# Products of the identity with itself in TensorE's waits, in the openings of three stages

**Trace summary.** How to read it: one execution, slowest core, us unless ns; L and a number is a source line. 1 busy time by engine, 2 the same in 40 slices (tenths; PEclk the granted TensorE clock), 3 DMA queues, 4 the chain that set the end, 5 groups by cost and what they waited for, 6 DMA issues and landing times. The chain is left out here.

```text
span 1699.6 us, 32210 instructions
## 1 busy us (share of the span) xinstructions
PE 1524.0 (90%) x10815; PEld 1389.8 (82%) x10816; DVE 1171.6 (69%) x2224; ACT 988.0 (58%) x1777; POOL 413.7 (24%) x583
## 2 busy tenths in 40 slices
PE   5982999946999999999999999999999999848997
PEld 5772999945899888889898889898989988728996
DVE  4887555548786786786787677678677688585553
ACT  5542222215778678677677767767867857562221
POOL 4131566650102111210200310300300210013443
PEclk9985999977999999999999999999999999968999
DMA  9212111156101101000010110010110111091221
GB/s 269 71 48 82 47 56 56 56 114 159 45 11 39 45 11 39 27 30 11 29 54 11 31 45 20 30 45 18 32 45 11 39 49 38 22 297 48 62 59 29
DMA packets 61935, 94.82 MB, mean 56 GB/s; under 512 B 15645, under 2 KB 46512, under 8 KB 61423
## 3 DMA queue, kind: packets, MB, share of 16 engines
q1 hardware_dynamic: 52606, 72.92, 14.8%
q0 software_dynamic: 9200, 20.21, 4.1%
HBM read 72.58 MB, written 21.06 MB: 55 GB/s over the span
## 5 line engine op out<-in xcount | busy, mean ns | idle before, releaser
L2746 DVE TENSOR_REDUCE a_nmx<-a_M 125x1 f32<-125x752 f32 x256 | 240.7, 940 | 128.9 <-PE a_M L2215 128.0
L2565 ACT ACTIVATE a_Phi<-a_S 125x756 fp32r<-125x756 f32 x288 | 231.1, 802 | 155.6 <-PE a_O L2338 145.9
L2871 DVE TENSOR_TENSOR a_Plo<-a_PT,a_Phi 125x756 fp32r<-125x756 f32 x288 | 281.2, 976 | 52.4 <-ACT a_PT L2565 51.6
L2565 ACT ACTIVATE a_PT<-a_S 125x756 f32<-125x756 f32 x288 | 229.8, 798 | 0.0
L1973 POOL TENSOR_TENSOR a_qlo<-a_work,a_qhi 127x750 fp32r<-127x750 f32 x48 | 79.3, 1660 | 575.7 <-PE a_S L2319 496.8
L2319 PE MATMUL a_S<-a_qhi,a_khi 128*125 128x378 f32 x576 | 155.2, 350 | 12.3 <-issue 6.4
L2331 PE MATMUL a_O<-a_Phi,a_vhi 125*128 125x378 f32 x576 | 150.2, 342 | 1.3 <-ACT a_PT L2565 1.3
L2338 PE MATMUL a_O<-a_Plo,a_vhi 125*128 125x378 f32 x576 | 147.4, 337 | 1.0 <-DVE a_Plo L2871 0.9
L2319 PE MATMUL a_S<-a_qlo,a_khi 128*125 128x378 f32 x576 | 146.9, 336 | 0.0
L2319 PE MATMUL a_S<-a_qhi,a_klo 128*125 128x378 f32 x576 | 146.6, 336 | 0.0
L2334 PE MATMUL a_O<-a_Phi,a_vlo 125*64 125x378 f32 x576 | 146.4, 335 | 0.0
(11 more groups left out here) (455 smaller groups left out, 3071.5 us busy)
## 6 DMA issues: line engine op xcount, KB each, us to landing
a_qhi<-a_rdens SPq DMA_DIRECT2D x48, 187.5 KB, 3.3
a_wkv<-a_w4k SPq DMA_DIRECT2D x8, 768.0 KB, 5.1
a_wq<-a_w4q SPq DMA_DIRECT2D x8, 768.0 KB, 6.7
a_wkv<-a_w4v SPq DMA_DIRECT2D x8, 768.0 KB, 5.6
m_w<-in_m_w SPq DMA_DIRECT2D x8, 576.0 KB, 9.5
m_X<-m_xn SPq DMA_DIRECT2D x8, 504.0 KB
m_w<-in_m_w SPq DMA_DIRECT2D x8, 384.0 KB, 9.3
m_w_ahead<-in_m_w SPq DMA_DIRECT2D x8, 384.0 KB, 7.6
```

Of the source, the lines that this page charges most:

```text
L2565: last = nc.scalar.activation(to[:, wd % 2, :].rearrange("p (a l) -> p a l", a=2), psS[wd % 2][0:P, :, 0:HP], ACT.Exp, scale=SCALE)
L2746: v.tensor_reduce(nmx[:, u % 2, c:c + 1], bank[0:P, :, 0:376], AX.XY, ALU.max, negate=True).then_inc(sg["max_ready"], 1)
L2871: v.tensor_tensor(Plo[:, wd % 2, :], PT[:, wd % 2, :], Phi[:, wd % 2, :].bitcast(F32), ALU.subtract).then_inc(sg["exp_rest"], 1)
```

**Timings so far.**

| | before |
|---|---|
| median of 3 runs | 1706.04 us (1701.09 to 1706.54) |
| the profiled execution's own time | 1701.42 us |
| its span | 1699.6 us |
| TensorE (PE) busy | 1524.0 us, 90% |
| VectorE (DVE) busy | 1171.6 us, 69% |
| ScalarE (ACT) busy | 988.0 us, 58% |
| mean granted TensorE clock | 0.949 |

**Reference program.**

```python
h = token_mixer(x)
h = h + linear_attention(layernorm(h))
h = h + gated_experts(layernorm(h))        # top 2 of 8: silu(x @ gate) * (x @ up) @ down
h = h + attention(layernorm(h))            # 12 heads, relative rows and columns
h = h + experts(layernorm(h))              # top 1 of 8: gelu(x @ W1 + b1) @ W2 + b2
```

**Patch.** TensorE's stream gets products of the 128 x 128 identity with itself, into a PSUM bank that nothing reads at that time (a new bank `spare` in the gated mixture, a half of `psH` in the last stage, halves of `psO` and `psM` in the attention). They stand in program order in front of the instructions that wait: before the tiles, the rank, the list and its later batches, the gathered tokens and (last stage) the shares; and at six places of the attention, the last before its final projection. Their counts are fixed numbers. No wait is added to or taken from any engine.

```diff
+        spare = ctx.enter_context(nc.psum_tensor(f"{name}_spare", [128, 512], F32)) if cfg.gated else psH[:, 1]
...
+            def keep_running(n):
+
+                for _ in range(n):
+                    nc.tensor.matmul(spare[:, 0:128], ident[:], ident[:], start=True, stop=True)
+
+            ahead_of = dict(zip(("tiles", "rank", "list", "sums", "gather", "second", "shares"),
+                                (16, 26, 60, 3, 28, 12, 0) if cfg.gated else (6, 18, 44, 3, 26, 8, 12)))
...
+            keep_running(ahead_of["tiles"])
             for g in range(NT // GROUP):
                 turn_tiles(g)
...
+            keep_running(ahead_of["rank"])
             pe.wait_ge(s_m, 1)
...
+            keep_running(ahead_of["list"])
             pe.wait_ge(s_who, 1)
             for k in range(top):
                 for t in range(NT):
                     if t % LANES == 0:
+                        if k or t:
+                            keep_running(ahead_of["sums"])
                         pe.wait_ge(s_b, (k * NT + t) // LANES + 1)
...
             for j in range(2):
+                keep_running(ahead_of["second" if j else "gather"])
                 pe.wait_ge(s_in[j], 16)
...
             if not cfg.gated:
+                keep_running(ahead_of["shares"])
                 probabilities()
...
+            def keep_running(n, bank):
+
+                for _ in range(n):
+                    nc.tensor.matmul(bank[:, 0:128], ident[:], ident[:], start=True, stop=True)
...
                 for m, (side, runs) in enumerate(TABLE_SETS):
+                    if m == 4:
+                        keep_running(idle, psO[:, 1])
                     bank_free(m)
...
                 if last_batch:
                     value_tables(i, 1)
+                    keep_running(10, psM[:, 1])
                     boundary((i, 1), None)
...
+            keep_running(52, psO[:, 1])
             turn_tokens(0, 0)
             turn_tokens(0, 1)
+            keep_running(14, psO[:, 1])
             waiter(pe, 0)("columns_ready", 1)
             turn_tokens(0, 2)
+            keep_running(7, psO[:, 1])
             for n in range(4):
+                if n == 2:
+                    keep_running(16, psO[:, 1])
                 keys_part(0, 0, n)
...
-            query_tables(None, 0, 0, False)
+            query_tables(None, 0, 0, False, 12)
             boundary(None, (0, 0))
```

More of the change, by code:

```diff
@@ L2170, in token_values, with query_tables @@
                 last.then_inc(sg["v_product"], 1)
-            def query_tables(old, i, half, turned=True):
+            def query_tables(old, i, half, turned=True, idle=0):
                 wait = waiter(pe, i)
```

**Effect.** Run time stayed within half a per cent, down by 0.29%.

| | before | after |
|---|---|---|
| first timing, median | 1706.04 us (3 runs) | |
| timed together, median of 20 runs each | 1701.72 us (1699.6 to 1713.39) | 1699.24 us (1691.78 to 1704.49) |
| ratio after / before | | 0.9971 (95% interval 0.9957 to 0.9985) |
| span of the profiled execution | 1699.6 us | 1693.7 us |
| its own time | 1701.42 us | 1695.47 us |

The account below looks back on a forecast made before the run. The prediction took the openings to be bound by cross-engine chains, mostly VectorE and DMA, with TensorE waiting at clock 0.50. Gains of about 10.5 us, less 1.5 for late starts, left 9: 1697 us, range 1689 to 1704.

Parts of the forecast that it names:

- It takes nothing off VectorE or the DMA; only TensorE's own links shorten.: Whole kernel: time comes back only where another engine waits for TensorE, a little under half of such a link.
- After the gather 2.5 us come back.: Gated opening, after the gather: 2.81 busy us at clock 0.50 and about 2.2 more until it rises return 2.5.
- The last stage gains almost nothing up to the gather, then 2.5.: Last stage: VectorE works back to back up to the gather, so almost nothing returns there; afterwards 2.5 us.
- The attention's opening gives 2.5, the projection 1.: Attention: its opening becomes 2.5 us shorter and its final projection 1 us shorter.
- A product costs 0.23 us.: Each added product of 128 columns takes about 0.23 us, twice that at half clock; 60 make 13.6 us.
- Sum and total: All openings and the final projection return about 10.5 us; 1.5 off for late starts leaves 9.
- The products outlast their waits by several microseconds, 1718 us.: Each opening, strongest way to a slower kernel: clock rises too late, products take 0.45 us each, about 1718 us; slower had 0.07.

Follow-up runs that it names:

- the second series: The full change, unedited, timed again against the kernel before, on one chip with two other kernels: ratio 0.9963 (0.9942 to 0.9984), median 1697.17 us, 12 runs.

**Why the prediction was right in direction, and what it mis-sized.**

The main cause of the gain is the clock in the three openings. Before, TensorE stood idle in most of the waits, the granted clock was 0.50 from 140 to 170 us, and the first of the two products that count the tokens (rank) took 1.00 us; with the identity products the clock stayed at 1.00 there and that product took 0.59. With products of 32 x 32 at the same places, as many instructions, the clock was 0.50 and the product took 1.00 again. In the first pair of traces, one execution of each kernel, the three openings and the last tables with the projection are 8.8 us shorter. The timed gain is smaller, ratio 0.9971 (0.9957 to 0.9985) and 0.9963 (0.9942 to 0.9984) in two series, about 5 and 6 us. In that pair the attention's batches between the openings and the projection gave 3.85 us back, since the clock was at 0.50 there for 20.5 us and not for 13.6, and the gated experts, where nothing was added and the clock was never at 0.50, happened to be 2.22 us shorter. That small products did not move the time clearly back (ratio 0.9981, 0.9961 to 1.0000) leaves the cause shown for the links and the openings, and argued for the whole time.

Point by point:

- "It takes nothing off VectorE or the DMA; only TensorE's own links shorten." Right. In the gated opening 0.88 us came from the turns and logits (0.5 forecast) and 0.72 from the rank products, from the mask to the copy of the totals (0.9 forecast, from a link of 1.84 us that adds two durations which overlap; VectorE waited 1.73). The list gave 0.50 up to VectorE's copy (0.6), of which 0.36 reached the first gathered tile.
- "After the gather 2.5 us come back." This is the term of the gated opening that failed most: 0.84 us came. The first expert's products did shrink from 3.56 to 2.03 us, but VectorE had an addition of 1.36 us in front of the multiplication whose result TensorE needs next, and TensorE's wait for that result grew from 0.41 to 1.36 us. Busy time at half clock was taken for time on the path. The gated opening as a whole gave 2.80 us, not 4.5.
- "The last stage gains almost nothing up to the gather, then 2.5." The second half was right: 2.68 us between the first gathered tile and the second tile's turn. Up to the gather 1.19 us came: 1.41 in the turns and logits (17.12 us before, 15.71 after), and 0.2 lost behind them. But 0.64 of the 1.41 only makes up for the late first turn that is told below, as the next turns waited for VectorE in both kernels.
- "The attention's opening gives 2.5, the projection 1." Both terms were too large. The opening gave 1.19 in the first pair of traces, and 1.55 between the means of the five traces with 128 x 128 products in it (51.14) and the four without (52.69). The last tables with the projection gave 0.90 in that pair, but over all traces they took 45.62 us in the mean of six with such products ahead of the projection and 43.44 in the mean of three without, a loss of 2.2.
- "A product costs 0.23 us." It cost 0.226. The 60 did make the list late at its start: its first batch began 0.9 us after VectorE had written the lanes for it (150.34 and 151.26 us). At its end nothing was left of that: the last batch's weights waited for VectorE once more (0.23 us). The six products ahead of the last stage's turns did outlast their wait: the first turn came 8.36 us after the projection's start with them, and 7.72 with the products in the attention alone.
- Sum and total: 10.5 less 1.5 for late starts, so 9, was forecast for the openings, and 8.8 stood in the first pair of traces. That these agree is luck: the terms missed in both directions, and over all nine traces the means give 2.7 us for the gated opening, 1.5 for the attention's and 3.0 for the last, less the 2.2 lost around the projection, 5.1 in all. What the forecast left out, without a word, is the attention's loop, whose length moves with the clock by up to 10 us between traces. And it set out from 1706.04 us, the median of three runs, where 20 runs gave 1701.72. The measured 1699.24 us lies in the range of 1689 to 1704, and the gain of 4.9 us by the ratio is about half of the 9. At 0.29% the gain falls just inside the class "within 0.3%", which had a chance of 0.21, and not in the one over 0.3% with 0.72; the second series gave 0.37%.
- "The products outlast their waits by several microseconds, 1718 us." Did not come; the two delays above are 0.9 and 0.64 us.

With the products in the attention alone the kernel took 1.0014 and 1.0015 times the time before, with those in the two mixtures alone 0.9977, and with all but those of the attention's opening 0.9990. These do not add up as the openings do. In their traces the difference lies in the attention's loop and in the last tables, at the low clock. Whether the products' place decides that, or the chance of the execution, was not settled.

**What to carry to other kernels.**

Work that nothing reads can hold TensorE's clock through a wait, and is worth its place where TensorE's next link ends a chain; a link in front of a busy VectorE gives back less than it shrinks (here 0.84 us came where the first expert's products shrank by 1.53). Before such a gain of some microseconds is put down to a change, the untouched stages have to be compared too, their length and their time at the low clock: here one such stage differed by 3.6 us between executions of one kernel, against a gain of about 5. To tell the clock from the added instructions, put as many small products in the same places.

**What the runs showed of the hardware.**

The clock falls not only in waits. In the trace of the kernel before TensorE was busy for 982.76 of the 1010 us from 430 to 1440 us, which is nearly all of the attention's loop, and the clock was at 0.50 for 13.6 us of the batches there. It fell while TensorE worked on the many small products of the relative tables (up to 48 instructions in a row, of 64 columns by 81 to 84). In the first trace of the changed kernel it fell at about 945 us, and TensorE had been busy without a gap from 941.0 us on; so a busy TensorE did not by itself keep the clock at 1.00 here. Three traces of the changed kernel have the clock at 0.50 for 20.5, 23.9 and 17.1 us of the batches, at four boundaries each: three boundaries are common to all, the fourth lies at about 945 us in the first trace and at 541 in the two others. The Trainium skill, page "TensorE: Matmul & The Clock Gate", section "What's actually happening", says that where the clock changes depends on the clock gate's phase at the start of the kernel, and so varies between runs of the same kernel; these three traces agree, in the one boundary and in the lengths of time.
